# Four-layer float32 kernel on one core: products over 192 channels cut as 128 + 64 rows, position products in two column tiles

## The edit

- The 192 channels become two overlapping tiles of 128 rows: tile 0 holds channels 0 to 127, tile 1 channels 64 to 191. A product is one part with all 128 rows of one tile and one part with the 64 rows that are left: rows 64 to 127 of tile 1, or rows 0 to 63 of tile 0. The 64-row parts of a pair stand next to each other in the order of TensorE: pairs of halves for Q and K, of token tiles or column halves for V. For the MLP the batches are blocks 0-1 and 2-5 in the first half of the tokens, 0-3 and 4-5 in the second.
- In layer 1 (positions 16 wide) the products `rh` and `rw` of one half are issued in turn; they write PSUM rows 0 to 31 and 32 to 63. `rw` reads a copy of Q with turned positions, which ScalarE writes in addition.
- ScalarE reads both halves of Q or K after the second one. The permuted tokens of layers 0 and 2 lie in four pieces of PT.
- The selecting table HOT has its own, later transfer and semaphore, and GpSimd copies it to SEL in place of ScalarE.

```diff
 
-def chunk_units(c):
-    return [(kind, c, u) for kind in ("q", "k", "rh", "rw") for u in range(2)]
+def chunk_units(L, c):
+    first = [(kind, c, u) for kind in ("q", "k") for u in range(2)]
+    if L.pads:
+        return first + [(kind, c, u) for kind in ("rh", "rw") for u in range(2)]
+    return first + [(kind, c, u) for u in range(2) for kind in ("rh", "rw")]
 
...
-    for k, unit in enumerate(u for u in chunk_units(0) if u not in early):
+    for k, unit in enumerate(u for u in chunk_units(L, 0) if u not in early):
         out.append((*unit, k % 4))
         if L.pads and unit == ("q", 0, 1):
             out.append(("split", 0, 0, 0))
         if L.pads and unit == ("k", 0, 1):
             out.append(("split", 0, 1, 0))
     out += [("aug", h, 0, 0) for h in range(heads)]
-    return out + [("v", t, 0, 4 + 2 * (t % 2)) for t in range(L.vtiles)]
+    return out + [("v", t, 0, 4 + (t % 4 if L.pads else 2 * (t % 2))) for t in range(L.vtiles)]
 
 
 def windowed_attention(L):
 
     out = first_chunk(L, 4)
 
-    later, ahead = chunk_units(1), 2
+    later, ahead = chunk_units(L, 1), 2
     for j in range(ahead * L.max_units):
...
     OS = XNOS[:, 0:NT].rearrange("p (k t) -> p k t", k=2)
-    XT = sb(ctx, "XT", [CK, 2, NT])
+    XT = sb(ctx, "XT", [128, 2, NT])
     IDN = sb(ctx, "IDN", [128, 128])
...
     WARM = sb(ctx, "WARM", [128, 2])
-    WQKV = sb(ctx, "WQKV", [CK, 2, 3 * max(L.dim for L in LAYERS)])
+    WQKV = sb(ctx, "WQKV", [128, 2, 3 * max(L.dim for L in LAYERS)])
     COL = [sb(ctx, f"COL{L.index}", [128, 8 + 2 * L.chunks + FM]) for L in LAYERS]
...
             m["PT"] = sb(attn, f"PT{n}", [128, 4, PROBS])
-            m["XP"] = m["PT"][0:CK, 2:4, 0:NT]
             m["KC"], m["QM"] = m["PT"][0:L.rows - L.rel_row, 0, 0:L.keys], m["PT"][0:L.max_row - L.mask_row, 1, 0:NT]
             m["BV"] = sb(attn, f"BV{n}", [L.pc, HEADS, L.slot])
         else:
             m["q"] = sb(attn, f"QD{n}", [CK, NT])[:, :]
             m["k"] = sb(attn, f"KD{n}", [CK, NT])[:, :]
+            m["QX"] = m["OT"][0:CK, L.groups - 1, :]
             m["PT"] = sb(attn, f"PT{n}", [128, 2, 2, NT])
             m["KC"] = sb(attn, f"KC{n}", [L.rows - L.rel_row, TOK])[:, :]
...
     idn_in = count("idn_in", [1, 0, 0, 0], 16)
-    first_in = count("first_in", [3, 0, 0, 0], 16)
+    first_in = count("first_in", [2, 0, 0, 0], 16)
+    hot_in = count("hot_in", [1, 0, 0, 0], 16)
     sel_done = count("sel_done", [1, 0, 0, 0])
     const_in = count("const_in", [3, 4, 4, 0], 16)
...
 
+    def axes_of(L, step):
+
+        if L.pads:
+            return (step,)
+        return ("rh", "rw") if step == "rw" else ()
+
     def rel_views(L, m, step, u, bank, low):
 
         axis, rows = int(step == "rw"), L.per_chunk * L.win
@@ -624,6 +634,14 @@
         return [(inner[:, :, :, 8:], src[:, :, 0:EDGE, 0:EDGE - 8]), (right, src[:, :, :, EDGE - 8:]),
                 (bottom[:, :, :, 8:], src[:, :, EDGE:, 0:EDGE - 8])]
 
+    def deep_rows(w):
+
+        return slice(64 * w, 64 * w + 64)
+
+    def permuted(m, k, pair):
+
+        return m["PT"][:, 2 * k + pair, 2 * FIRST_EDGE:2 * FIRST_EDGE + 512]
+
     def v_rows(L, t):
         return EDGES if L.pads and t >= 2 * NB else 128
 
...
         load_columns(0)
+        sp.dma_start(HOT[:, :], io["hot"]).then_inc(hot_in.sem, 16)
         load_proj(0)
         load_constants(LAYERS[0])
...
         prepare(LAYERS[0])
+        pool.wait_ge(*hot_in.at(0, 0))
+        nc.gpsimd.tensor_copy(SEL[:, :], HOT[:, :]).then_inc(sel_done.sem, 1)
         for L, step, i, u, bank in all_steps():
             n, m = L.index, mem[L.index]
...
                 for k in range(2):
-                    for dst, src in zip(by_window(m["XP"][:, k, :]), by_place(image(XT[:, k, :]))):
-                        ins = nc.gpsimd.tensor_copy(dst[:, 2 * u:2 * u + 2], src[:, 2 * u:2 * u + 2])
+                    for dst, src in zip(by_window(permuted(m, k, u), 2), by_place(image(XT[:, k, :]))):
+                        ins = nc.gpsimd.tensor_copy(dst, src[:, 2 * u:2 * u + 2])
                 ins.then_inc(xp_done.sem, 1)
                 if u:
...
     def _(act):
-        act.wait_ge(*first_in.at(0, 2))
-
-        nc.scalar.activation(SEL[:, :], HOT[:, :], ACT.Copy).then_inc(sel_done.sem, 1)
+        act.wait_ge(*first_in.at(0, 1))
+
         nc.scalar.activation(WARM[:, :], EPS[:, :], ACT.Sqrt)
+        unit_bank = {}
         for L, step, i, u, bank in all_steps():
...
                 s = i
-                g = COL[n][0:CK, 4 * s:4 * s + 4]
+                g = COL[n][:, 4 * s:4 * s + 4]
                 if n and s + u == 0:
                     act.wait_ge(*columns_at(n))
                 for k in range(2):
                     act.wait_ge(*xt_psum.at(n, 4 * s + 2 * u + k))
-                    nc.scalar.activation(XT[:, k, u * 512:(u + 1) * 512], PS[0:CK, bank + k, :], ACT.Identity,
+                    nc.scalar.activation(XT[:, k, u * 512:(u + 1) * 512], PS[:, bank + k, :], ACT.Identity,
                                          scale=g[:, k:k + 1], bias=g[:, 2 + k:3 + k]).then_inc(xt_done.sem, 1)
             elif step in ("q", "k"):
-                if i and u == 0:
+                unit_bank[step, u] = bank
+                if u == 0:
+                    continue
+                if i:
 
                     act.wait_ge(*psum_of["rw"].at(n, 2 * (i - 1) + 1))
                     act.wait_ge(*(q_lo if step == "q" else k_lo).at(n, i - 1))
-                act.wait_ge(*psum_of[step].at(n, 2 * i + u))
-                dst = m[step][:, u * 512:(u + 1) * 512]
-                if step == "q":
-                    nc.scalar.activation(dst, PS[0:CK, bank, :], ACT.Identity, bias=COL[n][0:CK, 8 + i:9 + i])\
-                        .then_inc(q_done.sem, 1)
-                else:
-                    if i == 0 and u == 0:
-                        act.wait_ge(*skb_done.at(n, 0))
-                    pieces = [(dst, PS[0:CK, bank, :])]
-                    if L.pads and u == 1:
-                        here = FIRST_PAD - 512
-                        pieces = [(m["k"][:, 512:FIRST_PAD], PS[0:CK, bank, 0:here]),
-                                  (m["k"][:, edge_keys(1)], PS[0:CK, bank, here:])]
+                elif step == "k":
+                    act.wait_ge(*skb_done.at(n, 0))
+                for w in range(2):
+                    act.wait_ge(*psum_of[step].at(n, 2 * i + w))
+                    src, dst = PS[0:CK, unit_bank[step, w], :], m[step][:, w * 512:(w + 1) * 512]
+                    if step == "q":
+                        bias = COL[n][0:CK, 8 + i:9 + i]
+                        ins = nc.scalar.activation(dst, src, ACT.Identity, bias=bias)
+                        if not L.pads:
+
+                            turned = m["QX"].rearrange("r (b x y) -> r b y x", b=NB, x=IMG)[:, 2 * w:2 * w + 2]
+                            ins = nc.scalar.activation(turned, src.rearrange("r (b y x) -> r b y x", b=2, y=IMG),
+                                                       ACT.Identity, bias=bias)
+                        ins.then_inc(q_done.sem, 1)
+                        continue
+                    pieces = [(dst, src)]
+                    if L.pads:
+                        inner = 2 * INNER
+                        pieces = [(m["k"][:, w * inner:(w + 1) * inner], src[:, 0:inner]),
+                                  (m["k"][:, edge_keys(w)], src[:, inner:])]
                     for dst, src in pieces:
                         ins = nc.scalar.activation(dst, src, ACT.Identity, bias=SKB[n][:, i:i + 1], scale=L.scale)
                     ins.then_inc(k_done.sem, 1)
             elif step in ("rh", "rw"):
 
-                act.wait_ge(*psum_of[step].at(n, 2 * i + u))
-                if i and u == 0:
-                    for wait in chunk_read(L, i - 1):
-                        act.wait_ge(*wait)
-                for dst, src in rel_views(L, m, step, u, bank, 0):
-                    ins = nc.scalar.activation(dst, src, ACT.Copy)
-                ins.then_inc((rh_hi_done if step == "rh" else rw_hi_done).sem, 1)
+                unit_bank[step] = bank
+                for axis in axes_of(L, step):
+                    act.wait_ge(*psum_of[axis].at(n, 2 * i + u))
+                    if i and u == 0:
+                        for wait in chunk_read(L, i - 1):
+                            act.wait_ge(*wait)
+                    for dst, src in rel_views(L, m, axis, u, unit_bank[axis], 0):
+                        ins = nc.scalar.activation(dst, src, ACT.Copy)
+                    ins.then_inc((rh_hi_done if axis == "rh" else rw_hi_done).sem, 1)
             elif step == "scores":
...
 
-                hi_done, done = (rh_hi_done, rh_done) if step == "rh" else (rw_hi_done, rw_done)
-                dve.wait_ge(*hi_done.at(n, 2 * i + u))
-                for (lo, src), (hi, _) in zip(rel_views(L, m, step, u, bank, 1), rel_views(L, m, step, u, bank, 0)):
```

(132 more changed lines are left out.)

## The program it belongs to

```python
# layers 0, 1, 2; hd = 16, 48, 16, win = 14, 16, 14
xn  = layernorm(x, g1, b1)                 # over 192 channels
q, k, v = split(xn_windows @ w_qkv + b)    # contraction over 192
rel_h = einsum('bhqwc,qkc->bhqwk', q, Rh)  # one table slice per row position
rel_w = einsum('bhqwc,wkc->bhqwk', q, Rw)  # one table slice per column position
attn = softmax(scale * q @ k.T + rel_h[..., None] + rel_w[..., None, :])
x = x + (attn @ v) @ w_proj + b_proj
x = x + gelu(layernorm(x, g2, b2) @ w1 + b1) @ w2 + b2   # 192 -> 768 -> 192
# layer 3: Fourier transform, block products, soft shrink, inverse, residual
```

## Where the time went without the edit

| | before |
|---|---|
| time, median of 3 runs | 646.5 us (639.99 to 648.0) |
| profiled execution: its time / its span | 643.97 us / 642.2 us |
| granted TensorE clock, mean | 0.957 |
| TensorE busy (matmul) | 581.0 us, 90%, 3864 instructions |
| TensorE weight loads | 427.0 us |
| VectorE / ScalarE / GpSimd busy | 295.8 / 223.9 / 127.5 us |
| chain that ended last, by engine | PE 72%, DVE 12%, SP queue 5%, DMA 4%, issue 4%, ACT 3% |
| TensorE's waits, the longest sums | VectorE maxima (NM) 20.5 us; issue 7.6; normalised tokens 6.2; Gelu (HT) 4.7 |
| V products: layer 1 / layers 0 and 2 | 15.8 us (x64) / 11.8 us (x64) and 3.1 us (x16) |

### Profiler output for the unedited kernel

How to read it: one execution, slowest core, us unless ns; L and a number is a source line. 1 busy time by engine, 2 the same in 40 slices (tenths; PEclk the granted TensorE clock), 3 DMA queues, 4 the chain that set the end, 5 groups by cost and what they waited for, 6 DMA issues and landing times.

```text
span 642.2 us, 10099 instructions
## 1 busy us (share of the span) xinstructions
PE 581.0 (90%) x3864; PEld 427.0 (66%) x3864; DVE 295.8 (46%) x776; ACT 223.9 (35%) x439; POOL 127.5 (20%) x193
## 2 busy tenths in 40 slices
PE   6988889789989989899998899989888897899997
PEld 4566767675666677576766695665667675765776
DVE  4456766461132362534556543125567655700133
ACT  3314545524242124244352415134145446232120
POOL 6103010111004133161461306011030101120020
PEclk7799999698998989999999999997999899999999
DMA  5873556005213425725456304500736520110001
GB/s 153 192 167 70 135 108 165 0 5 125 68 38 95 85 76 114 175 75 108 110 111 144 103 1 116 119 19 13 173 64 140 105 80 1 38 27 1 0 1 49
DMA packets 21607, 54.06 MB, mean 84 GB/s; under 512 B 4560, under 2 KB 10248, under 8 KB 21464
## 3 DMA queue, kind: packets, MB, share of 16 engines
q1 hardware_dynamic: 21176, 53.32, 35.1%
q0 software_dynamic: 384, 0.10, 0.1%
HBM read 10.95 MB, written 0.79 MB: 18 GB/s over the span
## 4 chain that ended last, share of the span: by engine, by line
PE 72%; DVE 12%; SPq 5%; DMA 4%; issue 4%; ACT 3%; DVEq 0%; ACTq 0%
PE PS L1175 69%; DVE NM L1074 4%; PE PS L1191 2%; DMA QA<-REL 2%; DMA QA<-NR 2%; SPq L709 2%; SPq L719 1%; ACT REL L907 1%; SPq L701 1%; DVE REL L1059 1%; DVE OT L1106 1%; PE PS L1272 1%; ACT HT L948 1%; DVE HL L1084 1%; DVE NR L1096 1%
## 5 line engine op out<-in xcount | busy, mean ns | idle before, releaser
L1074 DVE TENSOR_REDUCE NM<-PS 98x2 f32<-98x392 f32 (+2 forms) x192 | 105.4, 567 | 81.2 <-PE PS L1175 80.1
L927 ACT ACTIVATE PT<-PS 98x392 f32<-98x392 f32 (+2 forms) x192 | 95.9, 517 | 74.2 <-PE PS L1175 71.6
L1175 PE MATMUL PS<-KA,QA 128*98 128x196 f32 (+3 forms) x432 | 91.2, 308 | 20.5 <-DVE NM L1074 20.5
L1175 PE MATMUL PS<-QA,KA 128*98 128x196 f32 (+2 forms) x480 | 93.3, 295 | 5.0 <-DMA QA<-NR 2.6
L1175 PEld LDWEIGHTS PS<-KA,QA 128*98 128x98 f32 (+3 forms) x432 | 64.4, 186 | 44.1 <-DVE NM L1074 28.0
L1175 PEld LDWEIGHTS PS<-QA,KA 128*98 128x98 f32 (+2 forms) x480 | 71.8, 186 | 17.3 <-issue 8.0
L1175 PE MATMUL PS<-XT,WQKV 96*96 96x512 f32 x128 | 66.4, 653 | 4.5 <-issue 3.5
L1175 PE MATMUL PS<-XT,W 96*128 96x512 f32 x144 | 65.2, 607 | 3.4 <-issue 3.4
L1175 PE MATMUL PS<-NR,SEL 128*98 128x392 f32 x144 | 53.6, 372 | 0.5 <-DVE NR L1096 0.5
L1175 PEld LDWEIGHTS PS<-W,HT 128*128 128x128 f32 x288 | 46.6, 190 | 9.6 <-ACT HT L948 9.6
L1175 PE MATMUL PS<-W,HT 128*128 128x192 f32 x288 | 48.7, 328 | 4.7 <-ACT HT L948 4.7
(11 more groups left out here) (105 smaller groups left out, 711.3 us busy)
## 6 DMA issues: line engine op xcount, KB each, us to landing
QA<-QHL SPq DMA_DIRECT2D x36, 192.0 KB
KA<-KHL SPq DMA_DIRECT2D x24, 228.0 KB
QA<-REL SPq DMA_DIRECT2D x24, 224.0 KB
QA<-QHL SPq DMA_DIRECT2D x12, 384.0 KB
KA<-KHL SPq DMA_DIRECT2D x12, 384.0 KB
KA<-PT SPq DMA_DIRECT2D x12, 380.0 KB
W<-in_w SPq DMA_DIRECT2D x6, 576.0 KB, 5.5
QA<-REL SPq DMA_DIRECT2D x24, 128.0 KB
```

The lines of the kernel that those rows point to most:

```text
L927: nc.scalar.activation(dst, src, ACT.Exp).then_inc(probs_done.sem, 1)
L1074: nc.vector.tensor_reduce(dst, src, AX.X, ALU.max, negate=True).then_inc(max_done.sem, 1)
L1175: return nc.tensor.matmul(dst, lhsT, rhs, start=start, stop=stop, skip_group_check=loose)
```

## Forecast, written ahead of the run

TensorE was taken to set the time, busy 581.0 of 642.2 us. Saving 45 us there less 12 us of new waits gives 33 us net: 646.5 - 33 = 613.5, say 614 us, range 596 to 636.

## Measured

The edit saved 3.0% of the run time.

The changed kernel took 626.06 us (median of 4 runs, 622.1 to 628.8) beside 646.75 us for the kernel before: ratio 0.9696, 95% interval 0.9603 to 0.9789. Every ratio and interval in this document is worked out from the fast runs of both kernels alone, so it need not be the quotient of the two medians. The profiled spans are 642.2 and 620.3 us, 21.9 us apart.

What follows compares the result with a forecast made beforehand.

Steps and rivals of the forecast that it cites:

- The cut of Q, K, V and the MLP: 128-row plus paired 64-row products save TensorE 10 to 21 us in Q and K, 11 to 16 in MLP, 4 to 8 in V.
- the ideal plus one unit per batch: Paired 64-row parts: a pair takes 7 units instead of 8 (ideal 6), the MLP 20 of 24 (ideal 18).
- The position products: Layer 1's products alternating between two column tiles: 0.092 us each falls to about 0.06, 35.3 us less 12.
- The sum of TensorE's time: All savings on TensorE together: 37 to 57 us, likely 45.
- The new waits: TensorE waits lose 12 us of the 45 saved: 4 for Gelu and 8 for Q and the relative axes.
- Gelu: MLP: batches delay Gelu before the second product, whose wait of 4.7 us grows by 4 us.
- The term of 8 us: New waits because Q leaves PSUM later and twice, and both relative axes fill their banks at once: 8 us.
- The rival: Half-array products in different row groups do not overlap: about 646 us, up to 652; no chance of its own given.

## Review

### Why the prediction was nearly right, and what it missed

**The measured outcome.** The kernel became 3.0% faster because the 64-row parts run in pairs on opposite halves of the array and the position products in two column tiles. With all 64-row parts on the same rows, and nothing else changed, it took 655.55 us, 1.7% slower than the kernel before. With the position products put back alone it took 633.29 us, against 626.06 with the whole change.

**The cut of Q, K, V and the MLP.** The prediction took 25 to 45 us of TensorE time off for these. Measured were 15.7 us for Q, K and V and 12.4 us for the MLP, 28.1 in all, at the low end. Q and K gave 14.0 us (forecast 10 to 21) and the MLP 12.4 (11 to 16), but V only 1.8, where 4 to 8 were forecast. The rule behind it, "the ideal plus one unit per batch", gave about the right numbers for the wrong reason. The overlap is about ideal: 47 us between the kernel with and the one without it, where a quarter of 179 us would be 45. What is lost is the change between 128-row and 64-row products, twice per batch. When the 64-row parts were widened to 128 rows in the order without overlap, TensorE's time fell by 23.4 us and the kernel from 655.55 to 634.42 us. With the MLP's parts alternating block by block the kernel took 651.69 us, and its products started every 1.055 us instead of every 0.86. That V gained so little fits this: its instructions are shorter (15.8/64 = 0.25 us each in layer 1, against 0.45 us in the MLP), so a change takes back more of what a pair saves. The Trainium skill ("TensorEngine Tiling (Array Packing)", Key Properties) says that changing the tiling mode, not just the tile, drains TensorE; these traces agree, at about 0.2 us a change. The same section says that different tiles can run in parallel, and the 47 us agree.

**The position products.** The prediction took 12 us off for two column tiles; they fell from 35.3 to 14.6 us, 20.7 less. The term itself was right: with the column tiles but without the turned copy of Q they took 23.1 us, 12.2 less. The other 8.5 us came from the copy, which the prediction counted only as a cost. It took all instructions at one mean of 0.092 us, but 16 of them that read Q in runs took 1.08 us and 16 that read it with a stride of 16 elements took 1.93 us. With the copy no product reads with a stride.

**The sum of TensorE's time.** Forecast 37 to 57 us, likely 45; measured 44.7. That it came so near is luck: V gave less than forecast and the position products more. By tile the parts add up to 48.8 us, 4.1 more than the whole fell; neighbouring groups overlap and the low clock falls in other stretches of the two profiles, and which of these makes the difference was not separated.

**The new waits: the step that failed.** The prediction set 12 us against the 45 us: 4 for Gelu, and 8 for Q leaving its banks later and twice and for both relative axes filling theirs at once. TensorE stood 22.8 us longer. Gelu was right, 4.3 us. The term of 8 us measured 12.7: 7.4 us for ScalarE's turned copy and 5.3 us more for the relative terms to leave their banks. And 5.0 us went into waits for the DMA that lays out the first head, 4.5 of them at once at the start, which the prediction did not have at all. With the smaller waits this is the distance between the forecast of 614 and the measured 626 us, since 44.7 less 22.8 is 21.9 us, the difference of the two spans, where 33 were forecast.

**Why the waits came.** In layer 1 the filling work (Q, K, positions) became shorter, but what TensorE waits for did not. The copy takes ScalarE 1.11 us an operation, where the plain one takes 0.67 us, and Q leaves its bank only after both. With the position products put back alone the kernel took 633.29 us: 21 us of TensorE work were worth 8.8 us of layer 1's span. Taking away the copy alone gave 626.95 us, nothing: TensorE stood 17.6 us in layer 1's attention (busy 159.55 of 177.14 us) instead of 26.2, and the strided read of Q gave 8.5 us back to its work. At the start, TensorE ends its first products by 32.3 us and the first head's layout is not there until 36.8. In the kernel without overlap TensorE ended them at 34.7 us, waited only 3.0 us and went on at 37.7, so a slower TensorE made the start hardly later. That the SP queue's row of DMA issues holds it up is what the chain of waits says; no run took it away.

**The rival.** The prediction's strongest way to the other side, row halves that do not overlap, at 646 to 652 us, was run in effect: 655.55 us.

**What stays open.** Layer 1's attention ran at a granted clock of 0.98 before and 0.94 after, the start at 0.79 before and 0.95 after: from 10 to 25 us the kernel before had 0.50, the lower level of 1.2 GHz, where the changed one had the full clock from 15 us on. TensorE had stood from 6.2 to 9.3 us in the kernel before, and only 0.2 us ahead of the first transposes in the changed one. These differences partly cancel over the span: by the means, 0.957 of 642.2 us and 0.961 of 620.3 us, the two profiles lost 27.6 and 24.2 us of full clock, so by this estimate some 3 of the 21.9 us can be the clock's, and the split by stage is less sure than the sum. Whether the change itself keeps the clock up at the start was not tried. The share of the moved selecting table was not tried; the first transposes begin 2.1 us earlier (9.34 to 7.24 us).

### What to carry to other kernels

A contraction of 192 is better cut 128 + 64 with the 64-row parts paired on opposite halves than 96 + 96, but only if the order gathers products of one size: here every change of size cost 0.2 us, and alternating them made the kernel slower than before. Count the changes before you count the saved units. And when the work that fills waits is made shorter, price each producer it was hiding (evictions, copies, layout DMAs): of 44.7 us saved on TensorE, 22.8 came back as waits. Look behind a group's mean, too: 0.092 us for each position product was 0.07 for one half of them and 0.12 for the other, which reads with a stride, and the copy that removed the stride saved 8.5 us of TensorE and no time, because TensorE waited for it.

### What the runs showed of the hardware that was not expected

- A change between 128-row and 64-row float32 products costs 0.19 to 0.23 us: 4.5 us for 24 changes in the MLP, 14.7 us for 72, 23.4 us for all 100. At such a change the two weight loads come together after 0.76 us without one, where otherwise one starts every 0.43 us with its product.
- Reading the moving operand with a stride of 16 float32 elements costs products of 64 columns nearly twofold: 16 instructions take 1.93 us, and 1.08 us where they read runs of 16 elements.
- Two column tiles side by side take as long as the slower of the two alone: 32 instructions, half of them strided, take 1.94 us, and 1.09 us with none strided. So the position products took 35.3 us one after another, 23.1 us in two column tiles and 14.6 us in two column tiles without the stride.
- ScalarE writes a turned copy of 96 x 512 in 1.11 us and a plain one in 0.67 us.
